# Rewriting the step orders of four engines in a macaron network with two sequences per core

**Profile.** One profiled execution on the slowest core, in us unless ns is written; L12 is line 12 of the kernel. 1 busy time (PEld: TensorE's weight loads), 2 busy tenths in 40 slices (PEclk: granted clock), 3 DMA queues, 4 the chain that ended last, 5 costly groups with the idle time before them and its releaser, 6 DMA issues.

```text
span 297.8 us, 5928 instructions; the slowest of 8 cores (295.5 to 297.8 us)
## 1 busy us (share of the span) xinstructions
PE 262.1 (88%) x1992; PEld 225.5 (76%) x1992; DVE 216.9 (73%) x776; ACT 195.3 (66%) x397; POOL 146.4 (49%) x189
## 2 busy tenths in 40 slices
PE   2399698878899879989999999978989599999995
PEld 1399588557566669789999999937556388999995
DVE  3799776589734467788878778967986549888672
ACT  2586798675574459588758768418658637689572
POOL 2033087831899406043657996333314406556752
PEclk9999779675555599999999999977556759999998
DMA  7889980000000000000599960000000000000000
GB/s 150 192 168 196 339 142 15 1 1 2 0 3 0 0 2 1 2 0 1 85 136 137 136 77 3 0 0 2 2 0 2 1 0 2 1 2 1 2 19 20
DMA packets 15711, 13.75 MB, mean 46 GB/s; under 512 B 1904, under 2 KB 13632, under 8 KB 15680
## 3 DMA queue, kind: packets, MB, share of 16 engines
q1 hardware_dynamic: 15680, 13.36, 25.6%
HBM read 12.04 MB, written 1.31 MB: 45 GB/s over the span
## 4 chain that ended last, share of the span: by engine, by line
PE 64%; DVE 10%; ACT 6%; SPq 6%; issue 4%; POOL 4%; DMA 4%; DVEq 0%; ACTq 0%; POOLq 0%
PE s_banks L232 7%; PE s_banks L262 6%; PE s_banks L534 6%; PE s_banks L234 6%; PE s_banks L233 6%; PE s_banks L256 6%; PE s_banks L257 6%; DMA ffn_down_raw<-in_down 4%; PE s_banks L590 3%; PE s_banks L541 3%; DVE s_junk L765 2%; PE s_banks L242 2%; SPq L1010 2%; PE s_banks L552 2%; PE s_banks L562 2%
## 5 line engine op out<-in xcount | busy, mean ns | idle before, releaser
L363 POOL TENSOR_TENSOR s_h_lo<-s_h,s_h_hi 128x512 fp32r<-128x512 f32 x56 | 75.5, 1357 | 79.5 <-ACT s_h L345 76.1
L340 ACT ACTIVATE s_h_hi<-s_scaled 128x512 fp32r<-128x512 f32 x96 | 59.7, 630 | 20.4 <-DVE s_scaled L391 12.7
L391 DVE SCALAR_TENSOR_TENSOR s_scaled<-s_banks,b,s_wb 128x256 f32<-128x256 f32 x128 | 54.1, 476 | 11.9 <-PE s_banks L234 11.1
L232 PE MATMUL s_banks<-s_x_hi,ffn_up_hi 128*128 128x256 f32 x192 | 58.6, 305 | 4.7 <-DVE ffn_up_lo L1025 4.1
L233 PE MATMUL s_banks<-s_x_lo,ffn_up_hi 128*128 128x256 f32 x192 | 56.0, 292 | 0.0
L234 PE MATMUL s_banks<-s_x_hi,ffn_up_lo 128*128 128x256 f32 x192 | 56.0, 291 | 0.0
L256 PE MATMUL s_banks<-s_h_hi,ffn_down_hi 128*128 128x256 f32 x192 | 50.6, 287 | 0.0
L257 PE MATMUL s_banks<-s_h_hi,ffn_down_lo 128*128 128x256 f32 x192 | 49.4, 281 | 0.0
L345 ACT ACTIVATE s_h<-s_scaled 128x512 f32<-128x512 f32 x76 | 47.2, 622 | 0.0
L232 PEld LDWEIGHTS s_banks<-s_x_hi,ffn_up_hi 128*128 128x128 f32 x192 | 38.6, 201 | 6.8 <-issue 4.9
L262 PE MATMUL s_banks<-s_h_lo,ffn_down_hi 128*128 128x256 f32 x192 | 39.0, 286 | 3.0 <-DVE s_h_lo L401 2.9
(11 more groups left out here) (162 smaller groups left out, 518.3 us busy)
## 6 DMA issues: line engine op xcount, KB each, us to landing
ffn_up_raw<-in_up SPq DMA_DIRECT2D x4, 512.0 KB, 12.0
ffn_down_raw<-in_down SPq DMA_DIRECT2D x4, 512.0 KB, 12.3
table_k<-curves_dram SPq DMA_DIRECT2D x16, 128.0 KB, 6.9
table_q<-curves_dram SPq DMA_DIRECT2D x16, 128.0 KB, 9.8
ffn_up_raw<-in_up SPq DMA_DIRECT2D x4, 256.0 KB, 7.2
ffn_down_raw<-in_down SPq DMA_DIRECT2D x4, 256.0 KB, 8.2
curves_dram<-s_curves SPq DMA_DIRECT2D x4, 256.0 KB, 14.5
wqkv<-in_wqkv SPq DMA_DIRECT2D x2, 192.0 KB, 3.5
```

Source lines behind the costliest of these rows:

```text
L232: mm(u, f.up_hi[:, k, :], m.x_hi[:, :], start=True, stop=False)
L340: nc.scalar.activation(m.h_hi[:, j % NH, :], m.scaled[:, j % NS, :], rounded).then_inc(s.hi_full, 1)
L363: nc.gpsimd.tensor_tensor(m.h_lo[:, j % NH, :], m.h[:, j % NH, :], m.h_hi[:, j % NH, :].bitcast(fp32), ALU.subtract).then_inc(s.lo_pool, 1)
L391: i = v.scalar_tensor_tensor(out=m.scaled[:, j % NS, k * T:(k + 1) * T], in0=s.ps[:, j % NU, k * T:(k + 1) * T], scalar=f.b1[:, 2 * j + k: ...
```

**Starting point.**

| | us |
|---|---|
| median of 3 timed runs (299.0 to 300.08) | 299.01 |
| span of the profiled execution, slowest core | 297.8 |
| spans of the eight cores | 295.5 to 297.8 |
| TensorE busy in it | 262.1 (88%) |
| VectorE busy | 216.9 (73%) |
| ScalarE busy | 195.3 (66%) |
| GpSimd busy | 146.4 (49%) |

**Computes.**

```python
x = L0_attn_x                                                  # (16, 256, 128)
x = x + 0.5 * ffn0(layernorm(x)); x = x + attn0(layernorm(x)); x = x + 0.5 * ffn0(layernorm(x))
x = x + 0.5 * ffn1(layernorm(x)); x = x + attn1(layernorm(x)); x = x + 0.5 * ffn1(layernorm(x))

def ffn0(x):                                                   # 8 experts, hidden 256, two chosen
    scores = sigmoid(x @ gate_w.T)
    _, sel = top_k(scores + expert_bias, 2)
    for e in range(8):
        xe = x * sum(where(sel == e, chosen_scores, 0.0))
        out += square(relu(xe @ w_up[e].T)) @ w_down[e].T
    return out

def attn0(x):                                                  # 16 heads, rotary half, one null key and value
    q, k = concat(x @ wq_sem, rope(x @ wq_geo)), concat(x @ wk_sem, rope(x @ wk_geo))
    return softmax(causal(q @ [k_null, k].T * scale)) @ [v_null, x @ wv] @ wo

def ffn1(x):                                                   # 8 experts, hidden 512, two chosen
    gate = x @ W_gate
    mask = softmax(where(gate >= kth_largest(gate, 2), gate, -inf))
    return mean over e of (relu(x @ W1[e] + b1[e]) @ W2[e] + b2[e]) * mask[e]

def attn1(x):                                                  # 16 heads
    q, k, v = split(x @ qkv_w.T + qkv_b)
    bias[h, i, j] = rel_pos_emb[min(i - j + 127, 254), h].sum()
    return softmax(causal(q @ k.T / sqrt(8) + bias)) @ v @ proj_w.T + proj_b
```

**Change tried.** The tables of all four engines are rewritten: how many steps each generator has is as before, and the order inside a stream too; only the interleaving of the streams (and of the preparation) differs. In attention on VectorE the semaphores `top_ready`, `slot_step` and `fin_step` are gone; the chains they made now go through the stream's `Link`, the one that the feed-forward stages use, and the wait for `top_ready` ahead of `null_d` is dropped, since the link has waited for it before.

```diff
--- before.py
+++ after.py
@@ -88,25 +88,25 @@
 
 TURNS = {
     "vector": (
-        "004003333333330333303121000200021000331000201001111111111011010011100010010001100000000001101111111111111111"
-        "100000010011100000010001000100101110011101110101100001101001000110000111101001000111000110101111001001100100"
-        "110001110001100000010101101011101110011111110011101111110001100010000110001000100101001001111010010110111101"
-        "111111111"),
+        "004033033033333000132102003333000101330110011210110011112011010101100001010001000000000010111111111111111111"
+        "100000010011100010001000000100110110110011100111001011000100111000011000110100100110010101101111001100010110"
+        "100011100100100000011001011101110111101011111100111011110001100010000011001001011000101111101111010111101011"
+        "001011101"),
     "scalar": (
-        "002222020220200000100000130300031011131101111111011131010000013133111111000000000000000000100111011111110111"
-        "111101101001000010000000100001101110111011111010111000010000010000100001010011010001100101101111011100110000"
-        "111111111111110111100000000000000000000010010111111111110111111111101010000100000001000000101010001001110011"
-        "10010111101111111111111111"),
+        "020020222000022010000001002300113111011113111103101110013000011111111000000000000003000010011311011111101111"
+        "111010110001001000010000310000101111011011010101110110010000100100001010010000110011001010010111110011000011"
+        "111111111111110111100000000000000000000101101011110111111011111111011010000100000010000100101011001010011111"
+        "11011111101111010111001101"),
     "gpsimd": (
-        "001000212110000021221111100200002020022121211221111010100011100010000201020011100101001111111111000001111100"
-        "1000000001010111111111"),
+        "010001000110001111110000200000121112111101202100202221211010022000220022100011000010111111111111000001111100"
+        "1000000111101011011101"),
     "tensor": (
-        "000000000000120000000000001001000001000101110111111111111011111111111111101000010000000010010011100001010011"
-        "010001011000011100110001110111001111011011111011011001100100100100000001000000000100000101001011111101011111"
-        "011111010111000100101011110100000000100000100000100000100100011100010111110110000100011000001011111101111011"
-        "111110111001100001111111001111100111100100110001000101001011010001100110010101111001011101110011111011111101"
-        "101010010100100000100000000000100100000100000010010000111000100111111101001101011000100101111011111111111111"
-        "11111111111111111"),
+        "000000000000210010000000000001000110011110100110111111111011101111111111101000010000000010011010001001010100"
+        "110100001101100100110110100111001111011101111011010101100010100000110000000000011001000000010011111110111100"
+        "111101011001100100011111110100000000010001001000100000100101001100101000011011000011000110001011111101110111"
+        "110111100111111001110001111011100111101010100001001010001010110011000110110110101110101111001110011110111101"
+        "101010010100001001000000000010010000010001001000110101110111011111100111110111111111101110011101111110101000"
+        "00111010100111101"),
 }
 
 
@@ -467,8 +467,8 @@
 
 
 ATTN_SEMS = ("proj_psum proj_copied rotary_step qkv_ready hi_staged lo_staged slots_clear stage_ready null_prod null_score "
-             "kq_psum kq_copied s1_full s1_read top_ready slot_step slots_ready max_psum q2_ready s2_full s2_biased p_raw "
-             "from_pool pv_done o_copied ob_psum null_in for_pool fin_step rows_biased att_ready aT_psum aT_ready out_psum")
+             "kq_psum kq_copied s1_full s1_read slots_ready max_psum q2_ready s2_full s2_biased p_raw "
+             "from_pool pv_done o_copied ob_psum null_in for_pool rows_biased att_ready aT_psum aT_ready out_psum")
 HALF_HEADS = H // 2
 
 
@@ -755,7 +755,7 @@
             v.tensor_tensor(at[:, T:HC], at[:, T:HC], f.bias_k(h, P), ALU.add).then_inc(s.from_pool, 1)
 
 
-def attn_dve(nc, dve, s, g, f, n, b):
+def attn_dve(nc, dve, s, g, f, link, n, b):
     w, v = s.attn, nc.vector
 
     def maxima(h):
@@ -776,10 +776,8 @@
             if half == 0:
                 dve.wait_ge(s.null_score, 1)
             nulls = w.null_s[:, :].rearrange("p (t h) -> p t h", h=H)[:, :, here]
-            v.tensor_tensor(w.top[:, :, here], w.top[:, :, here], nulls, ALU.max).then_inc(s.top_ready, 1)
-            dve.wait_ge(s.top_ready, half + 1)
-        v.tensor_scalar(at[:, :, :, KQ:KQ + 1], top, -1.0, None, ALU.mult).then_inc(s.slot_step, 1)
-        dve.wait_ge(s.slot_step, 2 * b + half + 1)
+            link(v.tensor_tensor(w.top[:, :, here], w.top[:, :, here], nulls, ALU.max))
+        link(v.tensor_scalar(at[:, :, :, KQ:KQ + 1], top, -1.0, None, ALU.mult))
         v.scalar_tensor_tensor(out=at[:, :, :, KQ + 1:KQ + 2], in0=top, scalar=-1.0, in1=at[:, :, :, KQ:KQ + 1].bitcast(fp32),
                                op0=ALU.mult, op1=ALU.subtract).then_inc(s.slots_ready, 1)
 
@@ -824,7 +822,6 @@
             place_maxima(h // HALF_HEADS)
     if f.null:
         yield
-        dve.wait_ge(s.top_ready, 2)
         v.tensor_tensor(w.null_d[:, :], w.null_s[:, :], w.top[:, :, :].rearrange("p t h -> p (t h)"), ALU.subtract).then_inc(s.null_in, 1)
     else:
         for h in range(H):
@@ -843,11 +840,9 @@
     num, den = sums[:, :, :, 0:HD], sums[:, :, :, HD]
     if f.null:
         v.tensor_tensor(w.num[:, :, :, :], num, w.nulls[:, :, :, :], ALU.add)
-        v.tensor_tensor(w.den[:, :, :], den, w.null_p[:, :].rearrange("p (t h) -> p t h", h=H), ALU.add).then_inc(s.fin_step, 1)
-        dve.wait_ge(s.fin_step, 1)
+        link(v.tensor_tensor(w.den[:, :, :], den, w.null_p[:, :].rearrange("p (t h) -> p t h", h=H), ALU.add))
         num, den = w.num[:, :, :, :], w.den[:, :, :]
-    v.reciprocal(w.rden[:, :, :], den).then_inc(s.fin_step, 1)
-    dve.wait_ge(s.fin_step, 2 if f.null else 3)
+    link(v.reciprocal(w.rden[:, :, :], den))
     v.tensor_tensor(heads(w.att[:, :, :]), num, w.rden[:, :, :].unsqueeze(3).broadcast_to([P, ST, H, HD]), ALU.mult).then_inc(s.att_ready, 1)
     yield
     dve.wait_ge(s.out_psum, b + 1)
@@ -1120,7 +1115,7 @@
             links = [Link(dve, s.link) for s in streams]
             before = {"attn0": (load_attn, FOR_ATTN), "ffn1": (load_later, LATER)}
             in_turn("vector", [of_stream(s, dve, lambda s, f, n, c: ffn_dve(nc, dve, s, g, f, links[s.number], n, c),
-                               lambda s, f, n, b: attn_dve(nc, dve, s, g, f, n, b), before) for s in streams]
+                               lambda s, f, n, b: attn_dve(nc, dve, s, g, f, links[s.number], n, b), before) for s in streams]
                     + [prepare(), split_lo(dve, v, f0), constants()])
 
         @block.scalar
```

**Estimate beforehand.** TensorE was taken to bound the kernel, busy 262.1 of 297.8 us. A quarter of 9.9 us of waits saved gave 299.0 - 2.5 = 296.5 us, range 291.5 to 301.5.

**Effect.** The kernel now needs 8.4% more time.

The changed kernel takes 324.47 us (median of 4 runs, 323.11 to 325.39) against 299.0 us for the kernel before on the same chip: the ratio is 1.0836, with a 95% interval of 1.0801 to 1.0871. It is 25.5 us slower. The prediction had been 296.5 us. In what follows the ratios leave out disturbed executions, so that a ratio and the quotient of two medians can differ a little.

A forecast was written before the change was run, and what follows sets the result against it.

The forecast's parts named there:

- The diff leaves nearly all work alone.: All engines: only interleaving and VectorE's attention semaphores change, so tables gain only where TensorE waits for a step brought sooner.
- The semaphores bring nothing.: VectorE's attention chains: one counter per sequence replaces three, the same engine waits for the same instructions; 0 us.
- A quarter of three waits is saved, 2.5 us.: TensorE at stage borders and inside attention: waits of 4.1, 3.0 and 2.8 us, 9.9 together, of which 2.5 stay saved.
- The worst stretch: 230 to 235 us, TensorE busy 1.87 of 5 us: named the worst stretch among the waits that can move.
- The first loads and the last stage stay.: No gain at TensorE's 4.1 us wait for first split weights, nor from 260 us on, busy 34.55 of 38 us.
- The clock decides the range.: TensorE's clock, 0.50 from 70 to 95 us, sets the range's width; mixing feed-forward matmuls into attention could win or lose.
- The hoped-for gain from 70 to 95 us: Clock 0.50 though TensorE is busy 22.78 of 25 us; better mixing of feed-forward matmuls into attention could win some back.
- The way to a slower kernel,: Second attention: TensorE waits 0.5 us more and half clock reaches 5 us further, 2.5 us of work taking 5; 302 us.

The follow-up runs named there:

- short low parts and an early split together: Changed kernel with GpSimd's hidden-block low parts cut to 64 of 512 columns in parts of three stages, and `ffn1` weight-split steps at old places: 312.54 us, ratio 1.0417.

**Why the prediction was wrong.**

The kernel was forecast to go from 299.0 to 296.5 us, with 291.5 to 301.5 as the range, and took 324.5 us.

**The main cause.** The new order of steps places GpSimd's instructions of 1.3 us (512 columns, SBUF in and out) beside VectorE's short instructions at the borders between stages. A VectorE instruction with two SBUF inputs, or a cast or `tensor_scalar` from SBUF to SBUF, then waits until the GpSimd instruction has ended, and the profile counts that wait as busy time: 776 instructions take 239.0 us where they took 216.9 us. Summed over the instructions that are longer than their usual length, that excess was 5.6 to 8.8 us per core before and is 29.0 to 31.7 us with the change. Three links of the routing chain that take 0.17, 0.20 and 0.24 us took 1.27, 1.23 and 1.23 us each in a row. TensorE's waits for the routing weights and for the second layer's normalised rows rose from 0.9 and 0.5 us to 8.3 and 6.7 us, and between the first attention and the end of the fourth stage 85 us became 103 us. With part of GpSimd's instructions cut to an eighth of their columns (the rest of that work left out) and the weight split put back to its early places, under the same order of the two sequences, the third and the fourth stage took 35.6 to 35.8 and 52.7 to 54.0 us, against 42.1 to 42.9 and 59.7 to 62.1 us with the change alone and 33.9 to 35.5 and 51.0 us before. Those two stages hold 18 of the 25 us; on the slowest cores the second attention holds another 4 us, which go with half clock and not with the excess, and the last stage 2 us.

**"The diff leaves nearly all work alone."** This is the step that failed: the sum had no term for VectorE's instructions becoming longer, 22.1 us of its busy time. The instructions are the same and their lengths are not: I took the lengths of the rows of before for fixed and asked only where TensorE would wait for a step that comes sooner or later. Which instruction of VectorE's runs beside which of GpSimd's is also set by the tables. It could have been seen before the run: in the kernel before equal instructions of one line already differed much in length (the normalisation of the second layer's rows: 335 ns at least, 983 ns at most), and the new table of GpSimd brings 12 of the 16 steps that split the weights of the fourth stage into the third and fourth stages, where VectorE has four stage borders; 14 of the 16 had run before 95 us.

The Trainium skill states the rule on the page "SBUF — State Buffer", section "Who interferes with whom": VectorE and GpSimd share one pair of SBUF ports, and a VectorE instruction that has two SBUF inputs while GpSimd reads SBUF, or that runs in a two-port mode such as casts and `tensor_scalar` can enter, is held up for the whole of a GpSimd instruction that has started first. The traces agree: where the two instructions that split the transposed rows read PSUM in place of SBUF they took 407 to 426 ns each, where they had taken up to 1440 and 1524 ns; the scaling from PSUM kept its median of 475 ns and the reduction its 420 ns. Two of the 128 scalings were longer, up to 1326 ns, and these stood behind a `tensor_scalar` that was itself held up, and ended with it.

**The semaphores bring nothing.** Right: the old tables with the new link took 299.04 us, ratio 0.9995 (0.9977 to 1.0012).

**A quarter of three waits is saved, 2.5 us.** The three waits for ScalarE's copy of the sums, the normalised rows and the row maxima came to 9.9 us before and to 9.0 us after. So they shrank by 0.9 us together. The worst stretch, 230 to 235 us, where TensorE had been busy 1.87 of 5 us, was not filled: it has moved with the kernel to 255 to 260 us, where TensorE is busy 2.45 of 5 us. It was also the wrong list: 13.6 us were added to two waits that had not been on it, since they had cost 1.4 us.

**The first loads and the last stage stay.** Right for the loads: TensorE's wait for the first split weights is 3.7 us against 4.1 us, and the first attention ends at 110 us in both, though VectorE's excess is already 6 us there. Right for the last 38 us too (TensorE busy 34.77 us, 34.55 us before). The last stage as a whole took 2 us more (51.3 to 52.4 us against 49.1 to 49.3), with 3 us more of excess; short GpSimd instructions gave them back (49.3 to 50.1 us).

**The clock decides the range.** Its part was real and secondary. The hoped-for gain from 70 to 95 us did not come: the 0.50 there was a reading of two cores, the slowest among them, and over the eight cores it is 0.50 to 0.70 before and 0.58 to 0.69 now. In the stretch behind the first attention, which ran at 1.00 throughout before on the profiled core, it is a mean of 0.86 now, with spells at 0.50, that is at 1.2 instead of 2.4 GHz, behind stretches in which TensorE had waited. On the slowest cores half clock covers 109 us of the changed kernel and 94 us of before, which goes with TensorE's 9.6 us more of busy time. But it is not what makes the third stage long: at an equal clock of 0.95 to 0.96 that stage took 35.5 us on a core of the kernel before and 41.6 us on a core of the changed order with short GpSimd instructions, whose VectorE was busy 35.36 us against 28.31 us. With the weight split early as well, the stage had the same clock of 0.95 and took 35.6 us. No run changed the clock alone.

**The way to a slower kernel,** 2.5 us of half clock behind the second attention and 0.5 us more waiting, 302 us, had about an eighth of the size and missed the place of most of the loss. Something like it happened inside the second attention: it took 53.4 to 58.1 us against 53.9 to 55.1 us, and on the slowest cores 58.1 us with 51 us of half clock against 53.9 us with 38 us.

What remains open: with short low parts and an early split together the third and fourth stages are still some 3 us longer together than before, and VectorE's instructions are still up to 1.8 and 3.9 us longer than usual in them. Whether those 3 us are all contention or partly the places of the steps wasn't tried. The same holds for the part up to the end of the first attention, which the early split made some 6 us longer (112.6 to 115.1 us against 106.3 to 109.7 us before) with 9.1 to 10.0 us of excess against 2.0 to 5.2 us. And the medians of the cores differ by 22.0 us (296.5 and 318.5 us), the timed runs by 25.5 us: the rest goes to a wider spread of the cores (6.8 us from fastest to slowest against 2.3 us).

**What to carry to other kernels.**

Before an order of steps is changed on several engines, list which VectorE instructions have two SBUF inputs or are casts or `tensor_scalar` from SBUF to SBUF, and keep GpSimd's long SBUF instructions away from the chains among them that TensorE waits for; a step of GpSimd's that has slack belongs where VectorE works from PSUM. Count what it hits at its new place too: the weight split, put back to its early places alone, won 8.5 us in two stages and lost 6 us ahead of them. Compare an engine's busy time at an equal number of instructions first: if it grew, the instructions waited for something that the list of waits doesn't show. Look at a stretch on all cores before a hope rests on it, and follow a hole by what the kernel does there, not by its time. Where a short chain can't be kept clear, let it read PSUM, or try shorter GpSimd instructions, since each link waits for nearly one whole instruction. Here they were shortened by leaving work out; the same work cut into more, shorter instructions was not tried.

**What the runs showed of the hardware.**

- A chain of dependent VectorE instructions can lose nearly one whole GpSimd instruction (1.3 us) per link: 0.17, 0.20 and 0.24 us became 1.27, 1.23 and 1.23 us in a row, while GpSimd ran back to back.
- Reading PSUM in place of SBUF freed both the cast (407 to 426 ns each, up to 1440 ns before; its usual length rose from 277 to 407 ns) and the subtraction (424 to 425 ns, up to 1524 ns before), with one of its two inputs still in SBUF.
- A held-up instruction also delays those behind it: two that read PSUM took up to 1326 ns in place of 475 ns and ended with the `tensor_scalar` ahead of them, 0.1 us after GpSimd's fills.
- 40 us less work for GpSimd changed nothing in one order of steps (ratio 1.0003) and gave about 9 us in another.
